# Silu from ScalarE's table in the expert pairs, weighed on GpSimd, one product on VectorE

## The chip, the cores and the metric

One core of one Trainium2 chip. The metric is the device time of one execution in microseconds, from the profiler, as the median of several runs.

## The reference, cut to what matters

x is (1, 2048, 256) in fp32. One adaLN block: a layer norm with modulation, a Mamba layer (in_proj, causal convolution of 4 taps, x_proj, softplus of delta, a selective scan with 16 states, a gate, out_proj), a residual, a second norm, and a mixture of 64 experts (top 8) with one shared expert.

```python
logits = x @ gate_w.T
topv, topi = jax.lax.top_k(logits, 8)
rw = jax.nn.softmax(topv, axis=-1)
W = jnp.zeros((N, E)).at[jnp.arange(N)[:, None], topi].set(rw)
gu = jnp.einsum('nh,eih->nei', x, gu_w)          # 64 experts, gate and up 64 wide each
gate, up = (gu[..., :I], gu[..., I:])
inter = jax.nn.silu(gate) * up
inter_w = inter * W[:, :, None]
out = jnp.einsum('nei,ehi->nh', inter_w, dp_w)
sh_inter = jax.nn.silu(x @ sh_gate_w.T) * (x @ sh_up_w.T)
out = out + jax.nn.sigmoid(x @ sh_gate1_w.T) * (sh_inter @ sh_down_w.T)
```

In the scan, per step: state = exp(dt * A) * state + (dt * u) * B, y = sum over states of state * C.

## The kernel before, in words

**Stages.** The 2048 tokens are four chunks of T = 512. The program has five stages, p = 0 to 4: stage p runs the scan of chunk p (p up to 3) and the experts of chunk m = p - 1 (p from 1). Everything is fp32; features lie on the partitions, tokens along the free dimension. A stage has BODIES = 8 bodies of SLOTS = 4 quarters, 32 quarters in all. A quarter (i, c) holds two scan units (e = 0 and 1) of 128 channels by 512 tokens, and from i = 1 on one pair of experts j = (i - 1) * 4 + c, 28 of them. The last five pairs (28 to 32, LATE) come behind the quarters, without a scan; pair 32 is the shared expert alone (rows_of gives it 64 partitions). Between the quarters piece(k) puts small parts of other work: the router, the Mamba gate, and the front part of the next chunk (norm, in_proj, taps, x_proj, delta), which only stages 0 to 2 have.

**Order.** Each engine has its own program, written out by hand, and runs it in order; semaphores join them.

- ScalarE, a quarter (L638 to 648): copy_b in even quarters (L586, b to PSUM), Exp of unit 0 (decay, L578), pair_reads (L595), Exp of unit 1, in odd quarters save_carry (L592), then the piece. In stages from 1 on, from body 1, there is one PSUM bank for Exp's result, so each Exp waits for the scan before it (L577). pair_reads makes Tanh of half the gate result from PSUM into act (L599), then copies the up result from PSUM into up_w (L602, up_read).
- VectorE, a quarter (L1015 to 1028): d_bu (inputs, L875), scan of unit 0 (L889), pair_gate (L898: (tanh + 1) * gate, back into the gate bank), scan of unit 1, pair_weigh (L922: gate bank times up_w, into inter), then the piece. The shared pair has an operation more (shared_up, L905) and weighs by itself (L917). gating (L941) ends a scan stage; behind it come out_proj on TensorE, residual, norm and router.
- GpSimd, a quarter (L483 to 485): weigh_up (L467: up_w times the weights w_rep, in place), prod = states * C (L453), y += prod (L459).
- TensorE, a quarter (its quarter function): gate_up(j + 1), then down(j - 1), then the piece. gate_up (L1151 to 1180) waits until pair j - 1 of its j has been made, computes gate in one of two banks, then up in the single bank 2, ahead of which it waits for up_read. down (L1182) sums into two banks. Late pairs are interleaved with out_proj by hand: gate_up 29, down 27, gate_up 30, down 28, attn_out (L1225), down 29, gate_up 31, down 30, gate_up 32, and so on.
- SyncE issues the loads: w_gu four slots ahead (load_gate_up waits for up_ready of pair j - 4), w_down, w_rep, b_rep and c_repl.

**Tanh form.** Silu(g) = 0.5 * g * (1 + tanh(g / 2)). The 0.5 is folded into the routing weights (L987 and L994). In VectorE's pair:

```python
v.scalar_tensor_tensor(dst, act[rows, q, :], 1.0, gate_ps[q][rows, :], ALU.add, ALU.mult)
...
dve.wait_ge(act_ready, j + m * PAIRS + 1)
dve.wait_ge(upw_ready, j + m * (PAIRS - 1) + 1)
v.tensor_tensor(inter[:, q, :], gate_ps[q][:], up_w[:, q, :], ALU.mult).then_inc(inter_ready, 1)
```

Of the kernel before, what the change touches and what calls it, by code (L numbers as in the profile page):

```python
# [24 lines left out]
P = 128  # L25


def adaln_mamba_moe(nc, x_in, in_proj, conv_w, conv_b, x_proj, dt_proj, dt_b, a_log, d_skip,
# [7 lines left out]
    ALU = mybir.AluOpType  # L36
# [33 lines left out]
    with ctx:  # L70
        def sb(name, shape, dt=fp32):
            return ctx.enter_context(nc.sbuf_tensor(name, shape, dt))

        def sem(name):
            return ctx.enter_context(nc.semaphore(name))
# [60 lines left out]
        d_diag = w_rep[:, :, 0:P]  # L136
        act = sb("act", [P, 2, T])
        inter = sb("inter", [P, 2, T])
        up_w = sb("up_w", [P, 2, T])
        o_fm = tmp_b[:, 0:KH, :]  # L140

        logits = sb("logits", [P, TT, E + 1])
# [95 lines left out]
        pair_done = [sem(f"pair_done{i}") for i in range(SLOTS)]  # L238
        gate_ready = sem("gate_ready")
        up_ready = sem("up_ready")  # L240
        up_read = sem("up_read")
        upw_ready = sem("upw_ready")
        th_ready = sem("th_ready")
        act_ready = sem("act_ready")
        product_ready = sem("product_ready")
        inter_ready = sem("inter_ready")
# [179 lines left out]
        def _(pool):  # L426
# [35 lines left out]
            def weigh_up(m, j, s, arrivals):  # L462

                q = s % 2
                pool.wait_ge(wrep_arrived[s], (arrivals + m * LOADS[s]) * 32)
                pool.wait_ge(up_read, j + m * (PAIRS - 1) + 1)
                nc.gpsimd.tensor_tensor(up_w[:, q, :], up_w[:, q, :], w_rep[:, s, :], ALU.mult) \  # L467
                    .then_inc(upw_ready, 1)

            make_dtu(0)  # L470
# [26 lines left out]
        def _(sca):  # L497
# [97 lines left out]
            def pair_reads(m, j, q):  # L595
                sca.wait_ge(inter_ready, j + m * PAIRS - 1 + 2 * FREE)
                sca.wait_ge(up_ready if is_shared(j) else gate_ready, j + m * PAIRS + 1)
                rows = rows_of(j)
                nc.scalar.activation(act[rows, q, :], gate_ps[q][rows, :], ACT.Tanh, scale=0.5).then_inc(th_ready, 1)  # L599
                if not is_shared(j):  # L600
                    sca.wait_ge(up_ready, j + m * PAIRS + 1)
                    nc.scalar.activation(up_w[:, q, :], up_ps[:], ACT.Copy).then_inc(up_read, 1)  # L602

            def outputs(m):

# [77 lines left out]
        def _(dve):  # L683
# [206 lines left out]
                                     carry[:, d, bass.ds(i * HALVES + hf, 1)], ALU.mult, ALU.add) \  # L890
                    .then_inc(scan_done, 1)

            def pair_gate(m, j, q):

                dve.wait_ge(th_ready, j + m * PAIRS + 1)
                rows = rows_of(j)
                dst = act[rows, q, :] if is_shared(j) else gate_ps[q][:]
                v.scalar_tensor_tensor(dst, act[rows, q, :], 1.0, gate_ps[q][rows, :], ALU.add, ALU.mult) \  # L898
                    .then_inc(act_ready, 1)

            def shared_up(m, j, q):

                rows = rows_of(j)
                dve.wait_ge(act_ready, j + m * PAIRS + 1)
                v.tensor_tensor(up_ps[rows, :], act[rows, q, :], gate_ps[q][SH:2 * SH, :], ALU.mult) \  # L905
                    .then_inc(product_ready, 1)

            def pair_weigh(m, j, s, arrivals):

                q = s % 2  # L910
                o = (s + 2) % SLOTS
                dve.wait_ge(pair_done[o], arrivals + m * LOADS[o] - (1 if s < 2 else 0) + FREE)
                if is_shared(j):
                    rows = rows_of(j)
                    dve.wait_ge(wrep_arrived[s], (arrivals + m * LOADS[s]) * 32)
                    dve.wait_ge(product_ready, m + 1)
                    v.tensor_tensor(inter[rows, q, :], up_ps[rows, :], w_rep[rows, s, :], ALU.mult) \  # L917
                        .then_inc(inter_ready, 1)
                else:
                    dve.wait_ge(act_ready, j + m * PAIRS + 1)  # L920
                    dve.wait_ge(upw_ready, j + m * (PAIRS - 1) + 1)
                    v.tensor_tensor(inter[:, q, :], gate_ps[q][:], up_w[:, q, :], ALU.mult).then_inc(inter_ready, 1)  # L922

            def finish(m):

# [42 lines left out]
            def router(p, k):  # L968

                if k == 0:  # L970
                    dve.wait_ge(logits_ready, p + 1)
                    post_step(v.tensor_copy(logits[:].rearrange("p t e -> p (t e)"),
                                            logits_ps[:, 0:TT * (E + 1)]))
                    post_sync()
                    for t in range(TT):
                        post_step(v.max(top8[:, t, :], logits[:, t, 0:E]))
                    post_sync()
                    v.tensor_scalar(neg_max[:], top8[:, :, 0], -1.0, None, ALU.mult).then_inc(negmax_ready, 1)
                    for t in range(TT):
                        post_step(v.match_replace(knocked[:, t, :], top8[:, t, :], logits[:, t, 0:E], -3.0e38))  # L980
                    post_sync()
                    post_step(v.tensor_tensor(knocked, knocked, logits[:, :, 0:E], ALU.not_equal))
                elif k == 1:
                    dve.wait_ge(e_val_ready, p + 1)
                    post_sync()
                    post_step(v.tensor_tensor(e_val, e_val, knocked, ALU.mult))
                    post_step(v.tensor_scalar(w_tok[:, :, E:E + 1], sh_th[:], 1.0, 0.25, ALU.add, ALU.mult))  # L987
                    post_sync()
                    post_step(v.tensor_reduce(e_sum[:], e_val, AX.X, ALU.add))
                    post_sync()  # L990
                    post_step(v.reciprocal(e_sum[:], e_sum[:]))
                    post_sync()
                    for t in range(TT):
                        last = v.tensor_scalar(w_tok[:, t, 0:E], e_val[:, t, :], e_sum[:, t:t + 1], 0.5,  # L994
                                               ALU.mult, ALU.mult)
                    last.then_inc(wtok_ready, 1)

            def late_pair(m, j):
                pair_gate(m, j, j % 2)
                if is_shared(j):  # L1000
                    shared_up(m, j, j % 2)
                pair_weigh(m, j, j % SLOTS, j // SLOTS + 1)
# [8 lines left out]
            for p in range(CH + 1):  # L1011
# [3 lines left out]
                def quarter(i, c):  # L1015
                    pair = moe and not (isinstance(i, int) and i == 0)
                    j = (i - 1) * SLOTS + c
                    if scan:
                        inputs(p, i, c)
                        if not moe and (i > 0 or c > 0):  # L1020
                            beside(i * SLOTS + c - 1)
                        unit(p, i, c, 0)
                    if pair:
                        pair_gate(m, j, c % 2)
                    if scan:
                        unit(p, i, c, 1)
                    if pair:
                        pair_weigh(m, j, c, i)
# [38 lines left out]
        def _(pe):  # L1067
# [88 lines left out]
            def gate_up(m, j, s, arrivals):  # L1156
# [16 lines left out]
                    return  # L1173
                for ps, o, done in ((gate_ps[q], 0, gate_ready), (up_ps, P, up_ready)):
                    if o and not (isinstance(j, int) and j == 0):
                        pe.wait_ge(up_read, j + m * (PAIRS - 1))
                    for k in range(KH):
                        last = mm(ps[:], w_gu[:, s, k * 2 * P + o:k * 2 * P + o + P], h_moe[:, k, :],  # L1178
                                  start=(k == 0), stop=(k == KH - 1))
# [216 lines left out]
```

## Time and profile before

| | |
|---|---|
| median of 3 runs | 1263.36 us (1262.41 to 1265.26) |
| profiled execution | 1263.25 us, its span 1261.4 us |
| mean granted TensorE clock | 0.908 |
| TensorE busy | 1016.9 us (81%), 2400 matmuls |
| VectorE busy | 939.7 us (75%), 1123 instructions |
| GpSimd busy | 721.8 us (57%), 366 instructions |
| ScalarE busy | 482.6 us (38%), 859 instructions |
| DMA | 129.45 MB, mean 103 GB/s |

How to read it: busy times are per engine over the whole span, so the shares mix the stages. PE is TensorE, DVE VectorE, ACT ScalarE, POOL GpSimd, SP SyncE; L578 is line 578 of the kernel. In brackets stands the engine's idle time ahead of an instruction and what ended it. The stages lie at about 0 to 58 us (front of chunk 0), 58 to 250 (p = 0), 250 to 545 (p = 1), 545 to 845 (p = 2), 845 to 1075 (p = 3) and 1075 to 1261 (p = 4).

### The profile page before, as it was taken

Reading aid. Unit: us, or ns where it says so; the run is one execution under the profiler, and the core shown is the slowest. Engines: PE = TensorE matmul, PEld = TensorE weight load, DVE = VectorE, ACT = ScalarE, POOL = GpSimd, SP = SyncE. Lnnn points to the kernel's source line nnn. Section 1 sums busy time; section 2 is a strip of 40 time slices with the busy share of each in tenths; the row PEclk is TensorE's granted clock in tenths of the full one; section 3 lists DMA queues with packets and bytes.
Section 4 is the critical chain, followed back from the end, with each engine's and each line's share of the span. In section 5 each row is a group of like instructions: output and inputs, shape, how many; then the busy total and the mean of one; then the engine's idle time right before and its main releaser. Section 6 shows DMA issues by size and latency. Waiting matters only on the chain.

```text
span 1261.4 us, 10583 instructions
## 1 busy us (share of the span) xinstructions
PE 1016.9 (81%) x2400; PEld 448.7 (36%) x2400; DVE 939.7 (75%) x1123; ACT 482.6 (38%) x859; POOL 721.8 (57%) x366
## 2 busy tenths in 40 slices
PE   8457466766977996875886997785989989999998
PEld 4122122432423432432332433352333335444443
DVE  6688878699899779689899878869888886322222
ACT  3535255142523572143433473333444442222221
POOL 0234354255956996445875997636999993122221
PEclk9888688978987997997897998898999999999999
DMA  4111112133432542143342444233545542334441
GB/s 139 52 48 52 33 50 53 45 110 92 129 105 82 144 135 80 59 125 100 111 114 80 120 139 126 67 96 105 151 151 160 147 133 84 117 126 130 127 125 63
DMA packets 84497, 129.45 MB, mean 103 GB/s; under 512 B 11740, under 2 KB 32860, under 8 KB 84324
## 3 DMA queue, kind: packets, MB, share of 16 engines
q1 hardware_dynamic: 84144, 128.41, 34.3%
q10 hardware_dynamic: 308, 0.54, 0.1%
q8 instruction: 16, 0.26, 0.1%
q14 instruction: 29, 0.24, 0.1%
HBM read 126.01 MB, written 2.90 MB: 102 GB/s over the span
## 4 chain that ended last, share of the span: by engine, by line
PE 20%; DVE 12%; POOL 12%; issue 10%; ACT 2%; DMA 1%; SPq 0%; POOLq 0%; DVEq 0%; ACTq 0%
PE bank L1178 10%; POOL prod L453 7%; PE bank L1189 6%; POOL up_w L467 4%; DVE states L889 4%; DVE d_bu L875 2%; PE bank L1225 2%; DVE tmp_a L828 2%; ACT bank L578 1%; POOL y L459 1%; DVE inter L922 1%; PE bank L1170 1%; DVE x_norm L733 0%; PE bank L1243 0%; SPq L361 0%
## 5 line engine op out<-in xcount | busy, mean ns | idle before, releaser
L1178 PE MATMUL bank<-h_moe,w_gu 128*128 128x512 f32 x1024 | 501.9, 634 | 98.4 <-DVE inter L922 91.8
L453 POOL TENSOR_TENSOR prod<-states,c_repl 128x1024 f32<-128x1024 f32 x128 | 302.3, 2362 | 258.9 <-DVE states L889 248.0
L889 DVE TENSOR_TENSOR_SCAN states<-bank,carry,d_bu 128x512 f32<-128x512 f32 x256 | 323.6, 1278 | 40.1 <-ACT bank L578 23.3
L1178 PEld LDWEIGHTS bank<-h_moe,w_gu 128*128 128x128 f32 x1024 | 202.3, 203 | 383.1 <-issue 329.9
L578 ACT ACTIVATE bank<-dt,a_neg 128x512 f32<-128x512 f32 x256 | 173.6, 685 | 315.3 <-DVE states L889 315.3
L467 POOL TENSOR_TENSOR up_w<-up_w,w_rep 128x512 f32<-128x512 f32 x128 | 171.5, 1340 | 194.0 <-ACT up_w L602 173.1
L1189 PE MATMUL bank<-inter,w_down 128*128 128x512 f32 (+1 forms) x528 | 248.3, 593 | 1.4 <-DVE inter L917 1.4
L459 POOL TENSOR_TENSOR y<-y,prod 128x1024 f32<-128x1024 f32 x96 | 233.4, 2432 | 12.2 <-POOL prod L453 1.6
L875 DVE TENSOR_TENSOR d_bu<-dtu,bank 128x1024 f32<-128x1024 f32 x128 | 155.0, 1211 | 44.7 <-issue 28.0
L922 DVE TENSOR_TENSOR inter<-bank,up_w 128x512 f32<-128x512 f32 x128 | 87.7, 685 | 126.1 <-POOL up_w L467 125.1
L1189 PEld LDWEIGHTS bank<-inter,w_down 128*128 128x128 f32 (+1 forms) x528 | 99.7, 190 | 124.1 <-issue 123.6
L599 ACT ACTIVATE act<-bank 128x512 f32<-128x512 f32 x132 | 77.2, 585 | 158.9 <-PE bank L1178 146.8
L898 DVE SCALAR_TENSOR_TENSOR bank<-act,bank 128x512 f32<-128x512 f32 x128 | 87.1, 681 | 48.9 <-ACT act L599 48.9
L1112 PE MATMUL bank<-h_attn,w_in 128*128 128x512 f32 x128 | 78.5, 750 | 48.8 <-DVE z_gate L806 34.1
L1206 PE MATMUL bank<-prod,ident 128*128 128x512 f32 x128 | 75.3, 723 | 33.0 <-POOL prod L453 33.0
L602 ACT ACTIVATE up_w<-bank 128x512 f32<-128x512 f32 x128 | 75.7, 591 | 43.4 <-PE bank L1178 43.4
L828 DVE SCALAR_TENSOR_TENSOR tmp_a<-u_raw,w_conv,tmp_a 128x512 f32<-128x512 f32 x48 | 74.2, 1549 | 6.8 <-ACT u_raw L536 5.7
L592 ACT ACTIVATE carry<-states 128x4 f32<-128x4 f32 (+1 forms) x64 | 13.4, 210 | 145.3 <-DVE states L889 145.3
L1112 PEld LDWEIGHTS bank<-h_attn,w_in 128*128 128x128 f32 x128 | 28.1, 234 | 88.4 <-DVE z_gate L806 41.9
L1206 PEld LDWEIGHTS bank<-prod,ident 128*128 128x128 f32 x128 | 27.1, 225 | 78.2 <-POOL prod L453 50.5
L442 POOL TENSOR_TENSOR dtu<-dt,u 128x1024 f32<-128x1024 f32 x8 | 19.8, 2484 | 60.4 <-DVE dt L864 60.4
L586 ACT ACTIVATE bank<-b_rep 128x512 f32<-128x512 f32 x64 | 37.8, 590 | 7.2 <-DVE dt L864 6.2
(128 smaller groups left out, 637.5 us busy)
## 6 DMA issues: line engine op xcount, KB each, us to landing
w_gu<-pair_w SPq DMA_DIRECT2D x132, 256.0 KB, 2.7
w_rep<-w_scratch SPq DMA_DIRECT2D x264, 128.0 KB, 2.8
w_down<-pair_w SPq DMA_DIRECT2D x132, 128.0 KB, 2.1
b_rep<-bc_scratch SPq DMA_DIRECT2D x64, 256.0 KB, 3.8
c_repl<-bc_scratch SPq DMA_DIRECT2D x64, 256.0 KB, 4.4
x_tok<-x_in SPq DMA_DIRECT2D x4, 512.0 KB, 3.4
out_dram<-x_mid SPq DMA_DIRECT2D x4, 512.0 KB, 2.9
w_in<-in_proj SPq DMA_DIRECT2D x1, 1024.0 KB, 6.5
```

Source lines behind the costliest of these rows:

```text
L453: nc.gpsimd.tensor_tensor(prod[:, r], states[:, hf, 2 * r:2 * r + 2, :], c_repl[:, hf:hf + 1, :].to_broadcast([P, 2, T]), ALU.mult).then_i ...
L459: nc.gpsimd.tensor_tensor(y[:, 2 * r:2 * r + 2, :], y[:, 2 * r:2 * r + 2, :], prod[:, r], ALU.add).then_inc(acc_done, 1)
L467: nc.gpsimd.tensor_tensor(up_w[:, q, :], up_w[:, q, :], w_rep[:, s, :], ALU.mult) \
L578: nc.scalar.activation(da_bank(p, i, e)[:], dt[p % 2][:, d, :], ACT.Exp, scale=a_neg[:, d, bass.ds(i * HALVES + c // 2, 1)]).then_inc(da_r ...
L828: ins = v.scalar_tensor_tensor(tmp_a[:, b, :], u_raw[:, b, tap:tap + T], w_conv[:, b, tap:tap + 1], tmp_a[:, b, :], ALU.mult, ALU.add)
L875: v.tensor_tensor(d_bu[:, r], dtu[:, 2 * r:2 * r + 2, :], b_bank(p)[:].rearrange("p (a t) -> p a t", a=1).to_broadcast([P, 2, T]), ALU.mult) \
L889: v.tensor_tensor_scan(states[:, hf, d, :], da_bank(p, i, e)[:], d_bu[:, r, e, :], carry[:, d, bass.ds(i * HALVES + hf, 1)], ALU.mult, ALU ...
L922: v.tensor_tensor(inter[:, q, :], gate_ps[q][:], up_w[:, q, :], ALU.mult).then_inc(inter_ready, 1)
L1112: last = mm(piece_bank(index)[:], w_in[:, kh, b * P:(b + 1) * P], h_attn[:, kh, :], start=(kh == 0), stop=(kh == KH - 1))
L1178: last = mm(ps[:], w_gu[:, s, k * 2 * P + o:k * 2 * P + o + P], h_moe[:, k, :], start=(k == 0), stop=(k == KH - 1))
L1189: last = mm(out_ps[k][:], w_down[rows, s, k * P:(k + 1) * P], inter[rows, s % 2, :], start=False, stop=stop, skip_group_check=True)
L1206: last = mm(bank[2 * r + e][:], ident[:], prod[:, r, e, :], start=False, stop=False, skip_group_check=True)
```

## The change

ScalarE computes Silu of the gate result from PSUM straight into act, and no longer copies the up result. GpSimd multiplies act by w_rep in place, when act is there (act_ready). VectorE's gate operation goes; its one product reads act and the up result in PSUM, and waits for up_ready and upw_ready. So the up bank is held until that product: TensorE's wait ahead of up is now for inter_ready of the pair before. up_w and the semaphores up_read and th_ready go; the factor 0.5 leaves the routing weights. The diff, cut to its core:

```diff
@@ GpSimd, weigh_up
-                pool.wait_ge(up_read, j + m * (PAIRS - 1) + 1)
-                nc.gpsimd.tensor_tensor(up_w[:, q, :], up_w[:, q, :], w_rep[:, s, :], ALU.mult) \
+                pool.wait_ge(act_ready, j + m * PAIRS + 1)
+                nc.gpsimd.tensor_tensor(act[:, q, :], act[:, q, :], w_rep[:, s, :], ALU.mult) \
                     .then_inc(upw_ready, 1)
@@ ScalarE, pair_reads
-                nc.scalar.activation(act[rows, q, :], gate_ps[q][rows, :], ACT.Tanh, scale=0.5).then_inc(th_ready, 1)
-                if not is_shared(j):
-                    sca.wait_ge(up_ready, j + m * PAIRS + 1)
-                    nc.scalar.activation(up_w[:, q, :], up_ps[:], ACT.Copy).then_inc(up_read, 1)
+                nc.scalar.activation(act[rows, q, :], gate_ps[q][rows, :], ACT.Silu).then_inc(act_ready, 1)
@@ VectorE
-            def pair_gate(m, j, q):
-
-                dve.wait_ge(th_ready, j + m * PAIRS + 1)
-                rows = rows_of(j)
-                dst = act[rows, q, :] if is_shared(j) else gate_ps[q][:]
-                v.scalar_tensor_tensor(dst, act[rows, q, :], 1.0, gate_ps[q][rows, :], ALU.add, ALU.mult) \
-                    .then_inc(act_ready, 1)
-
             def shared_up(m, j, q):
                 rows = rows_of(j)
                 dve.wait_ge(act_ready, j + m * PAIRS + 1)
+                dve.wait_ge(inter_ready, j + m * PAIRS + 2 * FREE)
...
                 else:
-                    dve.wait_ge(act_ready, j + m * PAIRS + 1)
+                    dve.wait_ge(up_ready, j + m * PAIRS + 1)
                     dve.wait_ge(upw_ready, j + m * (PAIRS - 1) + 1)
-                    v.tensor_tensor(inter[:, q, :], gate_ps[q][:], up_w[:, q, :], ALU.mult).then_inc(inter_ready, 1)
+                    v.tensor_tensor(inter[:, q, :], act[:, q, :], up_ps[:], ALU.mult).then_inc(inter_ready, 1)
...
-                    post_step(v.tensor_scalar(w_tok[:, :, E:E + 1], sh_th[:], 1.0, 0.25, ALU.add, ALU.mult))
+                    post_step(v.tensor_scalar(w_tok[:, :, E:E + 1], sh_th[:], 1.0, 0.5, ALU.add, ALU.mult))
...
-                        last = v.tensor_scalar(w_tok[:, t, 0:E], e_val[:, t, :], e_sum[:, t:t + 1], 0.5,
-                                               ALU.mult, ALU.mult)
+                        last = v.tensor_scalar(w_tok[:, t, 0:E], e_val[:, t, :], e_sum[:, t:t + 1], None,
+                                               ALU.mult)
@@ TensorE, gate_up
                     if o and not (isinstance(j, int) and j == 0):
-                        pe.wait_ge(up_read, j + m * (PAIRS - 1))
+                        pe.wait_ge(inter_ready, j + m * PAIRS + 2 * FREE)
```

The two calls of pair_gate (late_pair, and between the scans of a quarter) go as well.

## Rows read from the trace of the kernel before

**Rows 1.** Windows: busy time by engine, steady scan stage and expert-only part

```profile
core 0 of [0], span 1261.4 us
core 0: us, PE busy (x) PEld busy (x) DVE busy (x) ACT busy (x) POOL busy (x), PEclk, DMA share, GB/s
876.00:960.00 84.00, 75.01 (x170) 30.71 (x169) 70.41 (x73) 38.09 (x71) 82.37 (x43) 1.00 0.49 149
1090.00:1240.00 150.00, 149.16 (x350) 65.94 (x349) 41.57 (x60) 34.66 (x58) 37.07 (x30) 1.00 0.41 127
```

**Rows 2.** Timeline: start, us, engine, line, operation [idle before]; steady quarter

```profile
890.19 0.69 ACT L578 ACTIVATE bank<-dt,a_neg 128x512 f32<-128x512 f32 x1 [1.35 <-DVE states L889]
...
890.23 2.37 POOL L453 TENSOR_TENSOR prod<-states,c_repl 128x1024 f32<-128x1024 f32 x1
...
890.27 0.69 DVE L922 TENSOR_TENSOR inter<-bank,up_w 128x512 f32<-128x512 f32 x1
...
890.82 0.58 ACT L599 ACTIVATE act<-bank 128x512 f32<-128x512 f32 x1
...
892.13 1.28 DVE L889 TENSOR_TENSOR_SCAN states<-bank,carry,d_bu 128x512 f32<-128x512 f32 x1
...
893.33 0.67 DVE L898 SCALAR_TENSOR_TENSOR bank<-act,bank 128x512 f32<-128x512 f32 x1
...
893.45 0.69 ACT L578 ACTIVATE bank<-dt,a_neg 128x512 f32<-128x512 f32 x1 [1.56 <-DVE states L889]
...
894.17 1.28 DVE L889 TENSOR_TENSOR_SCAN states<-bank,carry,d_bu 128x512 f32<-128x512 f32 x1 [0.17 <-ACT bank L578]
...
895.60 0.58 ACT L586 ACTIVATE bank<-b_rep 128x512 f32<-128x512 f32 x1
...
896.12 0.67 ACT L578 ACTIVATE bank<-dt,a_neg 128x512 f32<-128x512 f32 x1
...
1034.88 2.36 POOL L453 TENSOR_TENSOR prod<-states,c_repl 128x1024 f32<-128x1024 f32 x1
```

**Rows 3.** Timeline of ScalarE: start of the span, and the load for Ln

```profile
0.94 1.28 ACT L501 ACT_TABLE_LOAD   x1 [0.94 <-PEq L1388]
5.72 0.20 ACT L501 ACTIVATE c_th<-c_col 128x2 f32<-128x2 f32 x1 [3.50 <-DMA dtu<-wmod]
...
758.23 0.69 ACT L578 ACTIVATE bank<-dt,a_neg 128x512 f32<-128x512 f32 x1 [1.23 <-DVE states L889]
758.94 1.28 ACT L566 ACT_TABLE_LOAD   x1
760.23 2.00 ACT L566 ACTIVATE tmp_b<-tmp_a 128x1024 f32<-128x1024 f32 x2
```

**Rows 4.** Timeline of ScalarE in a quarter with convolution taps

```profile
652.14 0.69 ACT L578 ACTIVATE bank<-dt,a_neg 128x512 f32<-128x512 f32 x1
...
661.75 0.69 ACT L578 ACTIVATE bank<-dt,a_neg 128x512 f32<-128x512 f32 x1 [7.92 <-DVE states L889]
```

**Rows 5.** Timeline of GpSimd and ScalarE: four quarters with delta pieces

```profile
728.14 2.36 POOL L453 TENSOR_TENSOR prod<-states,c_repl 128x1024 f32<-128x1024 f32 x1
...
746.64 0.69 ACT L578 ACTIVATE bank<-dt,a_neg 128x512 f32<-128x512 f32 x1 [1.22 <-DVE states L889]
...
749.70 0.67 ACT L578 ACTIVATE bank<-dt,a_neg 128x512 f32<-128x512 f32 x1
...
754.72 2.37 POOL L453 TENSOR_TENSOR prod<-states,c_repl 128x1024 f32<-128x1024 f32 x1
```

**Rows 6.** Timeline: VectorE and TensorE at the seam before out_proj

```profile
807.88 0.67 DVE L922 TENSOR_TENSOR inter<-bank,up_w 128x512 f32<-128x512 f32 x1
...
818.86 1.88 PE L1189 MATMUL bank<-inter,w_down 128*128 128x512 f32 x4
...
820.58 7.07 PE L1225 MATMUL bank<-w_out,tmp_c 128*128 128x256 f32 x32
...
1053.84 7.17 PE L1225 MATMUL bank<-w_out,tmp_c 128*128 128x256 f32 x32 [1.37 <-DVE tmp_c L941]
```

More of the change, by code:

```diff
@@ L138, in adaln_mamba_moe @@
         inter = sb("inter", [P, 2, T])
-        up_w = sb("up_w", [P, 2, T])
         o_fm = tmp_b[:, 0:KH, :]
@@ L240, in adaln_mamba_moe @@
         up_ready = sem("up_ready")
-        up_read = sem("up_read")
         upw_ready = sem("upw_ready")
-        th_ready = sem("th_ready")
         act_ready = sem("act_ready")
@@ L993, in router @@
                     for t in range(TT):
-                        last = v.tensor_scalar(w_tok[:, t, 0:E], e_val[:, t, :], e_sum[:, t:t + 1], 0.5,
-                                               ALU.mult, ALU.mult)
+                        last = v.tensor_scalar(w_tok[:, t, 0:E], e_val[:, t, :], e_sum[:, t:t + 1], None,
+                                               ALU.mult)
                     last.then_inc(wtok_ready, 1)
             def late_pair(m, j):
-                pair_gate(m, j, j % 2)
                 if is_shared(j):
@@ L1022, in quarter @@
                         unit(p, i, c, 0)
-                    if pair:
-                        pair_gate(m, j, c % 2)
                     if scan:
```

## The prediction

> **What bounds the kernel now.** I read the windows by stage first. Where experts and scan run together with nothing beside them, GpSimd is busy 82.37 of 84.00 us: it sets the pace. In the last part, which has experts only, TensorE is busy 149.16 of 150.00 us [rows 1]. The change touches three engines, so the timeline of one quarter comes next [rows 2]. A quarter is GpSimd's product, its addition into y and its weighing of the up half, with nothing between: 24 quarters lie between the products at 890.23 and 1034.88, so 6.03 us each. VectorE and ScalarE take turns beside it: Exp at 893.45 starts 0.04 us after the scan of 892.13 has ended, the next scan starts 0.72 us after that Exp's start, and the Exp after it follows that scan by 0.04 us when no b copy comes first. VectorE's gate operation (893.33 to 894.00) lies wholly in the gap in which VectorE must wait for Exp anyway (893.41 to 894.17). I then looked for every table load of ScalarE [rows 3], at a quarter with convolution taps [rows 4], at quarters in which ScalarE has more to do [rows 5], and at the seam in which TensorE turns from pairs to out_proj [rows 6].
>
> **What the edits free.** VectorE loses 128 + 4 gate operations, at the 0.67 us of 893.33 some 89 us of work; ScalarE loses 128 copies like the 0.58 us operation at 895.60, some 75 us. On the path I cost both at zero. In a steady quarter the gate operation hides in Exp's gap and the copy in ScalarE's own wait (1.56 us idle before 893.45) [rows 2]; in a quarter with taps ScalarE stood idle 7.92 us before the Exp that ends VectorE's gap [rows 4]. If that cover were gone (Exp early), 0.67 us a pair would come back. Two exceptions: the very last pair loses one VectorE operation in a bare chain, -0.7 us; and the copies freed in ScalarE-bound quarters are counted inside their term below. GpSimd's weighing and VectorE's product keep shape and operand kinds, so nothing there. The factors 0.25, 0.5 and the dropped 0.5 cost nothing.
>
> **What Silu brings.** No row shows Silu. Its own length is bounded well: 0.58 us, as Tanh at 890.82. What matters is the table. Rows 3 show that the engine holds one set at a time: for Ln it loads (758.94), while Tanh stands between two Exps without a load (890.19, 890.82, 893.45). So Silu costs either nothing, like Tanh, or two loads a pair beside the scan, like Ln: one ahead of Silu, one ahead of the second Exp. That is a choice the rows do not settle; one curved function in three already stands outside, and I hold it much likelier that a fourth does. The Trainium skill (ScalarE: Activation LUTs, Table sets: the hidden batching unit) says that each named set has one expensive anchor, exp's with tanh and relu beside it, and sigmoid and gelu in sets of their own; by it Silu would switch, as I take it.
>
> The price of a load: Exp at 758.23 to load 0.71 us, load to next operation 1.29 us [rows 3]. The Trainium skill (ScalarE: Activation LUTs, What ACT_TABLE_LOAD costs) has about 2.66 us for every switch, load and drain together; the row has 1.29 us from the load's start to Ln's, and the sum goes by the row. By the Trainium skill's figure the time would be the fourth rival's.
>
> Does a load wait with the activation behind it? The first load ran at 0.94 us, though its activation waited for a DMA until 5.72 [rows 3]. So I take loads to run ahead of the wait.
>
> **Sum, term by term.**
>
> (a) Steady quarters. From first Exp to second Exp: 0.71 + 1.29 + Silu 0.60 + 1.29 = 3.89 us (before: 893.45 - 890.19 = 3.26). Second Exp to next first Exp: 0.72 + 1.28 + 0.04 = 2.04 us. Together 5.93 us; every other quarter has the carry and b copies first, 896.12 against the scan's end at 895.45, so 6.60. Mean 6.27 us, which beats GpSimd's 6.03: ScalarE becomes the bound by 0.24 us. Such quarters (the starts of GpSimd's products lie 5.9 to 6.4 us apart, no delta piece near): 27 in the last scan stage, 11 in each of the two before, 49. +11.8 us.
>
> (b) Quarters in which ScalarE has four more operations (delta's pieces). They take 754.72 - 728.14 = 26.58 us for four [rows 5]. With loads each is 3.89 plus 3.06 (746.64 to 749.70), every other one 0.63 more: 29.1 us for four, copies' gain included. Two stages: +5.0 us.
>
> (c) The quarter with Ln is ScalarE's too. One Exp can follow another across a scan in 2.04 us at least, so its first to second Exp grows by at most 3.89 - 2.04 = 1.85 us; I take 1.8. One quarter a stage has a gate's Tanh behind its second Exp (0.6 us, as 890.82). 2 x 1.8 + 3 x 0.6: +5.4 us.
>
> (d) Some 12 quarters in each of two stages are VectorE's, with taps and the like. From Exp at 652.14 to Exp at 661.75 there are 9.6 us [rows 4], and 3.89 fit. 0; without that cover +0.6 each.
>
> (e) The new wait on TensorE. up of pair j+1 now waits until VectorE has made pair j's product, where it waited for ScalarE's copy. Queued behind it are down of j-1, any projection piece, and gate of j+2; ScalarE's Silu of j+2 waits for that last. A set of four matmuls takes 1.72 us (818.86 to 820.58) [rows 6], so gate of j+2 is done 5.2 us after the product; Silu of j+2 comes only 896.12 - 890.27 + 0.71 + 1.29 = 7.9 us after it [rows 2], so this is hidden. Where an x_proj piece (8 matmuls, 3.4 us) stands between, gate is done at 8.6: 0.7 to 0.8 us at each of four such pieces, +3.0 us. SyncE's loads of w_gu wait for up too, but are four slots ahead and not late.
>
> (f) The seam. Before out_proj TensorE must do gate 29, gate 30, up 30 and so on. In the stages before the last scan it starts on them at the product of pair 27 (807.88) and goes without a pause into out_proj at 820.58; up 28 and down 26 were done already. Now these stand behind the product of 27: 2 x 1.72 = 3.4 us more. In the last such stage 1.37 us of TensorE's idle time stands ahead of out_proj at 1053.84, so 2.1 us. 3.4 + 3.4 + 2.1: +8.9 us.
>
> (g) Expert-only part. TensorE's round is 3 x 1.72 = 5.16 us a pair; from gate's end Silu (0.58), weighing (what two operations of 2.37 leave of 6.03, so 1.3) and product (0.69) take 2.6 us, and up of the next pair is due 5.16 us after it. Hidden, and no Exp stands between, so no loads. Its start pays: up 1 behind product 0 (+1.7), and one load ahead of the router's Exp (+1.3). With the end's -0.7: +2.3 us.
>
> (h) Exp at the start of two scan stages now needs a load, between 0 and 1.29 us each as ScalarE waits there or not; the middle, rounded down: +1.0 us.
>
> Sum: 11.8 + 5.0 + 5.4 + 3.0 + 8.9 + 2.3 + 1.0 = 37.4 us. The profiled execution took 1263.25 us with a span of 1261.4, 0.1 us below the median of 1263.36, so no correction: 1263 + 37 = **1300 us**, +3%. With (a) between 0.1 and 0.4 us a quarter, (d) up to 0.6, (e) and (f) between 4 and 20 us, this case has 1283 to 1320.
>
> **Rivals.**
>
> First: Silu switches, but the load stands behind the wait, so that Exp's load begins only when the scan is over. For: only one load in this trace shows which. Then a steady quarter is product to scan 1.86, scan 1.28, 0.04 + 1.29 + 0.72, scan 1.28, 0.12: 6.6 us, +0.56 x 49 = 27; each of 24 VectorE quarters gains a gap of 1.29 us, +31; the terms (b) to (h) 25. 1263 + 83 = 1346 us.
>
> Second: Silu shares Exp's set. No loads. (a), (b), (c), (h) vanish, the freed copies give back about 2 us in (b), (f) stays at 8.9, of (g) 1.0, (e) nothing. 1263 + 8 = 1271 us.
>
> Third, on the other side: no loads, and the freed VectorE time reaches the path in the quarters that VectorE sets. Place: the 24 quarters of (d); price 0.67 us each, 16 us, and 0.7 at the end; it decides if the second Exp is ready before the first scan ends, so that the gate operation and not Exp was the last. Rows 2 speak against: Exp starts after the scan, in one bank. 1263 - 17 = 1246 us.
>
> Fourth: each load costs twice, as if the engine stood still for another 1.29 us. Then 6.47 + 2.04 = 8.51 and 9.18 us a quarter, mean 8.84: +2.81 x 49 = 138, some 22 in (b), some 25 elsewhere. About 1448 us. Rows 3 speak against it: Ln starts 1.29 us after its load's start, and the load 0.02 us after the Exp's end. In the Trainium skill (ScalarE: Activation LUTs, What ACT_TABLE_LOAD costs) the second half is a drain of about 1.38 us.
>
> **Chances.** Forecast 0.60; load behind the wait 0.18; shared set 0.12; faster 0.05; double price 0.03; 0.02 unnamed. The range 1266 to 1356 takes in the forecast (0.60), nearly all of the first rival (0.16) and most of the second (0.08). A difference of 0.2% (2.5 us) is about what can be told from none here. Faster 0.05; within 0.2% 0.03; slower 0.92, all of it with loads or the seam.
>
> **What would show each step.** ScalarE's load count: 9 before; now 84 x 2 + some 7, about 184, each 1.28 us, first ones directly before Silu and Exp; ScalarE busy (482.6 in the table above) - 75 + 175 x 1.28, about 630 us; VectorE (939.7) about 850. Steady quarters at 6.03 us would refute (a), 6.6 would be the first rival, 8.8 the fourth. A load that starts right after Silu, while the scan still runs, confirms its place. GpSimd should show an idle gap of about 0.2 us a quarter that ends at a scan; TensorE's up should be released by VectorE's product; out_proj should start later, after the product of pair 27, by 3.4 us; the expert-only part should still show TensorE without pauses. The prediction is wrong if no load stands before Silu, or if up's wait makes Silu late in the steady quarters.

## The result, and the profile after

The changed kernel takes 1339.71 us (median of 4 runs, 1338.09 to 1340.83) against 1262.88 us (1261.39 to 1265.26): a ratio of 1.0606, interval 1.0585 to 1.0626. It is slower by 77 us. The direction was forecast and the time lies inside the range, but 37 us were forecast: the main sum was half of what came.

From the profile's page after, its span, the busy line, and groups with count, busy time, mean and idle time before:

```profile
span 1337.4 us, 10476 instructions
...
PE 1029.7 (77%) x2394; PEld 449.4 (34%) x2400; DVE 865.0 (65%) x991; ACT 648.7 (49%) x906; POOL 721.5 (54%) x366
...
L883 DVE TENSOR_TENSOR_SCAN states<-bank,carry,d_bu 128x512 f32<-128x512 f32 x256 | 323.6, 1278 | 161.0 <-ACT bank L575 144.5
...
L575 ACT ACT_TABLE_LOAD x90 | 115.5, 1283 | 12.4 <-DVE states L883 11.1
...
L596 ACT ACT_TABLE_LOAD x88 | 112.9, 1283 | 3.4 <-PE bank L1162 1.3
```

There are 184 loads (9 before): 90 ahead of Exp, 88 ahead of Silu, and 6 elsewhere, each 1.283 us. The count is the forecast one. ScalarE is busy 648.7 us instead of 482.6 (about 630 forecast), VectorE 865.0 instead of 939.7 (about 850 forecast). VectorE's scans now wait 144.5 us for Exp, a wait that was 23.3 us before. The loss by stages, read from the starts of GpSimd's products and of out_proj (all numbers from the timelines of both kernels):

```
from .. to                                      before    after   change   forecast
stage 0 up to the first product of stage 1      257.70   256.80     -0.9        0
32 quarters, stage 1 (first to last product)    256.48   274.59    +18.1     +9.0
32 quarters, stage 2                            257.14   273.91    +16.8     +9.0
32 quarters, stage 3                            195.61   219.93    +24.3     +7.1
last product to out_proj, three stages           30.66    32.78     +2.1     +8.9
out_proj to the next first product, 1 and 2      56.25    65.89     +9.6     +1.0
out_proj of stage 3 to the end                  207.56   213.50     +5.9     +2.3
```

Within a stage the intervals between products show the split. In stage 2, quarters with taps are unchanged to 0.02 us (12.07 and 12.08, 11.90 and 11.89, 12.66 and 12.67). Plain quarters alternate 5.97 and 6.57. But stage 3, from its fourth body on (quarter 12 of 32, where its loop begins), runs at 6.74 and 7.35 to 7.6.

**Where a load stands.** ScalarE's timeline in an unrolled quarter of stage 2, and then the timeline of three engines in the loop of stage 3:

```profile
690.95 0.69 ACT L575 ACTIVATE bank<-dt,a_neg 128x512 f32<-128x512 f32 x1
691.65 1.28 ACT L596 ACT_TABLE_LOAD   x1
692.95 0.60 ACT L596 ACTIVATE act<-bank 128x512 f32<-128x512 f32 x1
693.56 1.28 ACT L575 ACT_TABLE_LOAD   x1
699.28 0.69 ACT L575 ACTIVATE bank<-dt,a_neg 128x512 f32<-128x512 f32 x1 [4.43 <-DVE states L883]
```

Exp, load, Silu, load, and then 4.43 us of idle time before the second Exp: the load for Exp ran ahead of its wait, at 693.56, while the scan was still to come. This is the place that I took from the first load of the trace before. The load costs nothing here.

```profile
982.58 0.67 ACT L575 ACTIVATE bank<-dt,a_neg 128x512 f32<-128x512 f32 x1
...
983.27 1.28 ACT L596 ACT_TABLE_LOAD   x1
...
984.28 1.28 DVE L883 TENSOR_TENSOR_SCAN states<-bank,carry,d_bu 128x512 f32<-128x512 f32 x1 [0.33 <-DVE d_bu L869]
...
984.57 0.60 ACT L596 ACTIVATE act<-bank 128x512 f32<-128x512 f32 x1
...
985.68 1.28 ACT L575 ACT_TABLE_LOAD   x1 [0.51 <-DVE states L883]
...
986.97 0.69 ACT L575 ACTIVATE bank<-dt,a_neg 128x512 f32<-128x512 f32 x1
...
987.80 1.28 DVE L883 TENSOR_TENSOR_SCAN states<-bank,carry,d_bu 128x512 f32<-128x512 f32 x1 [2.23 <-ACT bank L575]
...
989.16 2.36 POOL L450 TENSOR_TENSOR prod<-states,c_repl 128x1024 f32<-128x1024 f32 x1 [1.34 <-DVE states L883]
```

Here the load for Exp starts at 985.68, 0.12 us after the scan of 984.28 has ended (985.56), and Exp 1.29 us later. It lies in the chain from scan to scan. The next scan starts at 987.80, 2.24 us after the last one's end, where the gap was 0.76 us before [rows 2]. GpSimd's product of 989.16 begins 7.35 us after the one before it. The whole trace says the same: of the 84 loads that stand between a pair's Silu and the second Exp beside a scan, 64 start directly behind Silu, and the 20 that do not are those of the loop's 20 quarters.

**An x_proj piece behind the up bank's wait**, timeline of stage 2 after:

```profile
739.63 3.60 PE L1130 MATMUL bank<-u,w_xp 128*128 128x512 f32 x8
...
741.57 2.35 POOL L450 TENSOR_TENSOR prod<-states,c_repl 128x1024 f32<-128x1024 f32 x1
...
743.26 0.60 ACT L540 ACTIVATE dt_low<-bank 128x512 f32<-128x512 f32 x1 [1.60 <-PE bank L1130]
...
744.44 1.22 DVE L869 TENSOR_TENSOR d_bu<-dtu,bank 128x1024 f32<-128x1024 f32 x1 [2.00 <-ACT bank L583]
...
750.31 2.37 POOL L450 TENSOR_TENSOR prod<-states,c_repl 128x1024 f32<-128x1024 f32 x1 [2.06 <-DVE states L883]
```

TensorE's piece ends at 743.2, and ScalarE's copy of its result waits 1.60 us for it. Behind that copy, in ScalarE's order, stand the b copy (VectorE's d_bu waits 2.00 us for it) and the next Exp with its loads. The products are 8.74 us apart. In the kernel before, the same copy waited for nothing, and they were 6.04 apart:

```profile
715.59 0.58 ACT L543 ACTIVATE dt_low<-bank 128x512 f32<-128x512 f32 x1
```

**A quarter with delta pieces**, ScalarE's timeline after:

```profile
772.17 0.21 ACT L589 ACTIVATE carry<-states 128x4 f32<-128x4 f32 x1 [1.35 <-DVE states L883]
...
772.29 0.67 ACT L546 ACTIVATE tmp_a<-bank,b_dt 128x512 f32<-128x512 f32 x1
...
774.71 0.58 ACT L583 ACTIVATE bank<-b_rep 128x512 f32<-128x512 f32 x1
...
775.23 0.67 ACT L575 ACTIVATE bank<-dt,a_neg 128x512 f32<-128x512 f32 x1
```

The pieces begin behind save_carry, which waits for the second scan (2.04 us after the second Exp's start), and the first Exp begins only behind the pieces and the b copy.

**Between out_proj and the next stage**, timeline after, then before:

```profile
872.77 4.65 POOL L439 TENSOR_TENSOR dtu<-dt,u 128x1024 f32<-128x1024 f32 x2
...
872.86 2.27 DVE L717 TENSOR_TENSOR newton<-rstd 128x4 f32<-128x4 f32 x1
...
875.16 2.27 DVE L719 SCALAR_TENSOR_TENSOR newton<-newton,var_eps 128x4 f32<-128x4 f32 x1
```

```profile
832.32 0.16 DVE L725 SCALAR_TENSOR_TENSOR newton<-newton,var_eps 128x4 f32<-128x4 f32 x1
...
834.86 4.73 POOL L442 TENSOR_TENSOR dtu<-dt,u 128x1024 f32<-128x1024 f32 x2
```

Two of the norm's tiny operations (128 by 4 elements) take 2.27 us each where they take 0.16, exactly while GpSimd makes delta times u. Before, these products began 14.3 us after out_proj, when the norm was all but over (its last operation ended at 835.04); now they begin 12.6 us after it, in its middle.

**Start of the expert-only part**, timeline after, then before:

```profile
1160.78 0.69 DVE L909 TENSOR_TENSOR inter<-act,bank 128x512 f32<-128x512 f32 x1 [9.79 <-POOL act L464]
...
1161.52 3.78 PE L1162 MATMUL bank<-h_moe,w_gu 128*128 128x512 f32 x4 [6.96 <-DVE inter L909]
...
1165.82 3.19 PE L1069 MATMUL bank<-zeros_bf 128*128 128x512 bf16 x14
...
1168.84 3.60 PE L1162 MATMUL bank<-h_moe,w_gu 128*128 128x512 f32 x8
...
1172.28 1.88 PE L1173 MATMUL bank<-inter,w_down 128*128 128x512 f32 x4
```

```profile
1087.33 3.19 PE L1085 MATMUL bank<-zeros_bf 128*128 128x512 bf16 x14
...
1090.53 0.69 DVE L922 TENSOR_TENSOR inter<-bank,up_w 128x512 f32<-128x512 f32 x1 [5.26 <-POOL up_w L467]
...
1094.87 1.88 PE L1189 MATMUL bank<-inter,w_down 128*128 128x512 f32 x4
```

From product 0 (1160.78) to the first down (1172.28) there are 11.5 us; before they were 4.3 us (1090.53 to 1094.87), as the filler had run ahead of the product. Up of pair 1, the opening of the sums, 14 filler matmuls (1165.82) and then gate and up of pair 2 are all queued behind the wait for product 0. The granted clock has a part in it too: TensorE stood idle for 6.96 us ahead of that up, the granted clock from 1161 to 1163 us was 0.50, which is 1.2 GHz, and up's four matmuls took 3.78 us where gate's four, just before the idle time, had taken 1.88 at a granted clock of 1.00. From there on the round is 5.15 us a pair in both kernels.

### The profile page after: what moved, and what is told of

It reads as the page before. It is cut to its first block and busy times, and to the rows that moved or that the text cites. A ratio compares the mean times of both kernels' runs of the same rounds, so it can differ in the third digit from the quotient of the medians.

```text
span 1337.4 us, 10476 instructions
## 1 busy us (share of the span) xinstructions
PE 1029.7 (77%) x2394; PEld 449.4 (34%) x2400; DVE 865.0 (65%) x991; ACT 648.7 (49%) x906; POOL 721.5 (54%) x366
## 5 line engine op out<-in xcount | busy, mean ns | idle before, releaser
L1162 PE MATMUL bank<-h_moe,w_gu 128*128 128x512 f32 x1024 | 516.2, 638 | 166.8 <-DVE inter L909 165.1
L883 DVE TENSOR_TENSOR_SCAN states<-bank,carry,d_bu 128x512 f32<-128x512 f32 x256 | 323.6, 1278 | 161.0 <-ACT bank L575 144.5
L1162 PEld LDWEIGHTS bank<-h_moe,w_gu 128*128 128x128 f32 x1024 | 198.1, 200 | 448.0 <-DVE inter L909 231.0
L464 POOL TENSOR_TENSOR act<-act,w_rep 128x512 f32<-128x512 f32 x128 | 169.9, 1327 | 209.6 <-ACT act L596 186.7
L1173 PE MATMUL bank<-inter,w_down 128*128 128x512 f32 (+1 forms) x528 | 262.8, 622 | 0.7 <-DVE inter L904 0.7
L909 DVE TENSOR_TENSOR inter<-act,bank 128x512 f32<-128x512 f32 x128 | 86.1, 673 | 181.5 <-PE bank L1173 144.4
L1173 PEld LDWEIGHTS bank<-inter,w_down 128*128 128x128 f32 (+1 forms) x528 | 108.8, 207 | 141.2 <-issue 140.8
L1190 PE MATMUL bank<-prod,ident 128*128 128x512 f32 x128 | 78.4, 749 | 31.9 <-POOL prod L450 31.9
L589 ACT ACTIVATE carry<-states 128x4 f32<-128x4 f32 (+1 forms) x64 | 13.5, 210 | 145.4 <-DVE states L883 145.4
```

The costliest lines, as they stand in the source:

```text
L464: nc.gpsimd.tensor_tensor(act[:, q, :], act[:, q, :], w_rep[:, s, :], ALU.mult) \
L883: v.tensor_tensor_scan(states[:, hf, d, :], da_bank(p, i, e)[:], d_bu[:, r, e, :], carry[:, d, bass.ds(i * HALVES + hf, 1)], ALU.mult, ALU ...
L909: v.tensor_tensor(inter[:, q, :], act[:, q, :], up_ps[:], ALU.mult).then_inc(inter_ready, 1)
L1173: last = mm(out_ps[k][:], w_down[rows, s, k * P:(k + 1) * P], inter[rows, s % 2, :], start=False, stop=stop, skip_group_check=True)
L1190: last = mm(bank[2 * r + e][:], ident[:], prod[:, r, e, :], start=False, stop=False, skip_group_check=True)
```

## The experiments

Theory A: the loads are most of the 77 us. Theory B: the held up bank is. Where one theory had an own part, it has an own letter, explained in the expectation of its run. In the diffs the `.then_inc` at a line's end is left out where it is not changed.

**1. The changed kernel with Tanh for Silu** (it leaves out the multiplication of gate by tanh + 1).

```diff
-nc.scalar.activation(act[rows, q, :], gate_ps[q][rows, :], ACT.Silu)
+nc.scalar.activation(act[rows, q, :], gate_ps[q][rows, :], ACT.Tanh, scale=0.5)
```

> The changed kernel with Tanh in Silu's place, so that no load stands beside the scan; it leaves out the product of tanh and gate, all else is as changed. Theory A (the loads are most of the 77 us): what is left is the held up bank and what follows from it, 6 us in the expert-only part, 2 x 4.5 us of GpSimd's delta products beside VectorE's norm, 1 to 3 us a seam: about 1280 us, steady quarters at 6.03 us. Theory B (the wait for the up bank is most of it): 1310 us or more, steady quarters well above 6.03.

Measured 1292.36 us, ratio 1.0229 (1.0208 to 1.0250). Nine loads, plain quarters at 6.03 us. The structure alone costs 29 us where 17 were expected. A holds: 47 of the 77 us go with the loads. But the rest was undersized: the first x_proj quarter takes 8 us instead of 6, the second 7.85, and out_proj comes 1.3 to 3.6 us later behind the last product.

**2. The kernel before with Silu for Tanh** (the gate operation's result is (silu + 1) times gate).

```diff
-nc.scalar.activation(act[rows, q, :], gate_ps[q][rows, :], ACT.Tanh, scale=0.5)
+nc.scalar.activation(act[rows, q, :], gate_ps[q][rows, :], ACT.Silu)
```

> The kernel before with Silu in Tanh's place and nothing else: VectorE still makes its gate operation, the up copy stays; the result of the gate operation is not the reference's. Theory A: the loads alone bring 2 x 17 us in the unrolled stages and 23 us in the last scan stage, about 1318 us. Theory B: under 1290 us.

Measured 1334.59 us, ratio 1.0579 (1.0541 to 1.0617): 72 us from the loads alone, where 55 were expected. Plain quarters of unrolled code take 6.44 and 7.06 us, 0.48 us more than in the changed kernel: that is the up copy, which now lies in ScalarE's chain. In the loop they take 6.74 and 7.34, as in the changed kernel. So 72 (loads) and 29 (structure) are 24 us more than 77. The change takes the copy out of a chain that the loads made the bound, by an estimate 29 unrolled plain quarters at 0.48 us, 14 us. That longer quarters cover a part of the bank's wait would explain the rest; no run shows that part by itself.

**3. The changed kernel with all bodies written out.**

```diff
-    LAST_BODIES = 3
+    LAST_BODIES = 8
```

> The changed kernel with all 8 bodies of the last two stages written out instead of 3 bodies and a loop. Theory C (in a loop a load stands behind its wait, in unrolled code ahead of it): 20 quarters go from 7.1 to 6.3 us, 1340 - 16 = 1324 us. Rival D (the loop quarters are long for another reason, as TensorE's work or the b copy): 1340 us, and the load still starts after the scan.

Measured 1324.89 us, ratio 1.0502 (1.0473 to 1.0532), 15 us less than the changed kernel. ScalarE's timeline at a place of stage 3 that was in the loop:

```profile
981.96 0.67 ACT L575 ACTIVATE bank<-dt,a_neg 128x512 f32<-128x512 f32 x1
982.65 1.28 ACT L596 ACT_TABLE_LOAD   x1
983.94 0.60 ACT L596 ACTIVATE act<-bank 128x512 f32<-128x512 f32 x1
984.55 1.28 ACT L575 ACT_TABLE_LOAD   x1
985.85 0.69 ACT L575 ACTIVATE bank<-dt,a_neg 128x512 f32<-128x512 f32 x1
987.89 0.69 ACT L575 ACTIVATE bank<-dt,a_neg 128x512 f32<-128x512 f32 x1 [1.35 <-DVE states L883]
```

The load for Exp (984.55) now follows Silu with nothing between, Exp follows the load, and the quarter is 987.89 - 981.96 = 5.93 us, the number that the prediction worked out; with the alternate ones the mean is 6.27. All 84 loads between Silu and Exp beside a scan now start directly behind Silu. C holds: the same program has these loads behind their waits with a loop and ahead of them without.

**4. The kernel before, written out** (the same edit).

> Control for the last: the kernel before, written out in the same way. Both theories: 1263 us within 2 us, as GpSimd sets 6.03 us a quarter in either form.

Measured 1262.16 us, ratio 0.9991 (0.9979 to 1.0003). A loop by itself costs nothing that can be told here; it costs only through the loads.

**5. Delta times u after the norm.**

```diff
                     for signal in dbu_done:
                         pool.wait_ge(signal, p * QUARTERS // HALVES + FREE)
+                    pool.wait_ge(xn2_ready, p)
```

> The changed kernel with one wait more on GpSimd: delta times u of the next chunk starts only when VectorE's norm has been made (xn2_ready). Theory E (GpSimd, freed early because weighing pair 31 no longer waits for its up half, makes these products beside VectorE's tiny norm operations, which then take 2.27 us instead of 0.16): from out_proj to the next stage's first product 33 us become 28, twice: 1340 - 10 = 1330 us. Rival F (these 5 us are TensorE's, by the held up bank): 1340 us or more.

Measured 1331.58 us, ratio 1.0554 (1.0512 to 1.0595), 8 us less than the changed kernel. Timeline of the same place:

```profile
869.23 0.16 DVE L718 TENSOR_TENSOR newton<-rstd 128x4 f32<-128x4 f32 x1
...
869.82 1.38 DVE L728 TENSOR_SCALAR x_norm<-x_mid,mean_var,rstd 128x256 f32<-128x256 f32 x4
...
871.44 4.66 POOL L440 TENSOR_TENSOR dtu<-dt,u 128x1024 f32<-128x1024 f32 x2 [2.26 <-DVE x_norm L728]
```

These two operations are back at 0.16 us, and GpSimd starts after the norm; one other still takes 1.27 us (at 867.93), beside the weighing of pair 31, as in the changed kernel. From out_proj to the next product there are 27.85 us in both stages, 33.0 and 32.9 without this wait. E holds. These 10 us are not wholly seen in the time, because the second x_proj quarter of stage 2 takes 9.84 us here instead of 8.14. Here the freed engine, GpSimd, did the harm: weighing pair 31 no longer waits for up and its copy, so GpSimd is through earlier, and its next work falls on VectorE's chain.

**6. The opening of the sums and the filler ahead of pair 1**, in the expert-only part.

```diff
-                        elif k == SLOTS:
+                        elif k == (SLOTS if scan else SLOTS - 1):
```

> The changed kernel, in the expert-only part alone: opening the two sums and the 14 matmuls that keep TensorE busy stand ahead of gate and up of pair 1 instead of behind. Theory G (the 7 us lost at that part's start are up of pair 1 plus this filler, both queued behind the wait for product 0): the filler's 4 us come back, 1336 us. Rival: they overlap something else and the time stays at 1340.

Measured 1334.60 us, ratio 1.0562 (1.0544 to 1.0580). That part is 209.63 us instead of 213.50: 3.9 us, as G says. Product 0 is 7.7 us ahead of the first down, not the 4.3 of the kernel before: up of pair 1 still waits for product 0, and TensorE, idle for 2.55 us ahead of it, is granted 0.73 from 1160 to 1163 us.

**7. The wait for the up bank alone, in the kernel before.**

```diff
-                        pe.wait_ge(up_read, j + m * (PAIRS - 1))
+                        pe.wait_ge(inter_ready, j + m * PAIRS + 2 * FREE)
```

> The kernel before with one edit: TensorE's wait ahead of up is for the product of the pair before, not for ScalarE's copy. Theory H (the held bank costs at x_proj pieces, at the seams and at the start of the expert-only part, nothing in steady quarters): 2 x 4 + 3 x 2 + 6, about 1283 us, without stretched norm operations as the weighing still waits for the up copy. Rival: it costs nothing by itself, 1265 us, and the 29 us of the Tanh form come from GpSimd's earlier start.

Measured 1287.71 us, ratio 1.0185 (1.0167 to 1.0203), 23 us. From out_proj to the next first product there are 27.23 us in both stages: no stretched norm, as the weighing still waits for the copy. The quarters cost 8.6, 8.1 and 3.5 us (in stage 2 the x_proj ones take 8.06 and 8.08 instead of 6.04 and 5.98, and the last quarter 13.5 instead of 10.8), the expert-only part 7.1. H holds, with the last quarter undersized.

**8. Silu without the gate operation, the up half still copied and weighed.**

```diff
-v.tensor_tensor(inter[:, q, :], gate_ps[q][:], up_w[:, q, :], ALU.mult)
+v.tensor_tensor(inter[:, q, :], act[:, q, :], up_w[:, q, :], ALU.mult)
```

with pair_gate and its calls removed, Silu into act, and the factor 0.5 gone from the weights.

> The kernel before with Silu into act, VectorE's gate operation gone, the up half still copied by ScalarE and weighed by GpSimd, so the up bank is freed early. Against the run with Silu and the gate operation (1335 us). Theory (VectorE's freed time lies in the gap before Exp and is worth nothing): 1333 us. Rival (it reaches the path in the quarters that VectorE sets): 1318 us.

Measured 1352.98 us, ratio 1.0715 (1.0689 to 1.0741): neither. With 132 VectorE operations fewer it is 18 us slower than run 2. Groups by line of this run, and then of run 10, which differs in one operand:

```profile
L453 POOL TENSOR_TENSOR prod<-states,c_repl 128x1024 f32<-128x1024 f32 x128 | 325.2, 2541 | 307.3 <-DVE states L889 294.7 <-PE bank L1203 12.1
...
L922 DVE TENSOR_TENSOR inter<-act,up_w 128x512 f32<-128x512 f32 x128 | 127.3, 995 | 168.2 <-POOL up_w L467 167.4
```

```profile
L453 POOL TENSOR_TENSOR prod<-states,c_repl 128x1024 f32<-128x1024 f32 x128 | 301.8, 2358 | 315.7 <-DVE states L889 303.4 <-PE bank L1203 12.2
...
L922 DVE TENSOR_TENSOR inter<-bank,up_w 128x512 f32<-128x512 f32 x128 | 86.4, 675 | 172.3 <-POOL up_w L467 164.5 <-ACT bank L599 7.8
```

The product with both operands in SBUF takes 0.995 us in the mean, with one in PSUM 0.675; GpSimd's product beside it 2.54 instead of 2.36. The mean hides two sizes: 108 of the 128 take 0.66 to 0.69 us, as in run 10, and 19 take 2.7 to 2.8 us. All of these 19 start 0.05 to 0.18 us after a GpSimd operation and end 0.55 us after it, so the operation is not slower by itself: the later one waits for the earlier. Every quarter with taps got 0.35 to 0.8 us longer, which neither theory had. The Trainium skill (GPSIMD Engine Reference, 1. Specifications) says that GpSimd's SBUF interfaces are shared with VectorE and that there is contention with VectorE instructions with two SBUF inputs. By that rule the norm's stretched operations in the changed kernel, which run 5 removed, and this product are one thing; the traces agree, with 2.27 against 0.16 us and 2.7 to 2.8 against 0.67.

**9. Repairs 3, 5 and 6 together.**

> The changed kernel with three repairs at once: all bodies written out, delta times u after the norm, and the opening of the sums ahead of pair 1. If the three causes are separate, their gains add up: 1340 - 15 - 8 - 5 = 1312 us. What would be left over the kernel before, some 49 us, is loads in unrolled code and the held bank. If they overlap: 1318 us or more.

Measured 1312.22 us, ratio 1.0380 (1.0355 to 1.0406). The gains add up (15 + 8 + 5 by their medians), so the three causes are separate.

**10. As 8, with Silu written back into the gate bank.**

```diff
-nc.scalar.activation(act[rows, q, :], gate_ps[q][rows, :], ACT.Silu)
+nc.scalar.activation(act[rows, q, :] if is_shared(j) else gate_ps[q][:], gate_ps[q][rows, :], ACT.Silu)
...
-v.tensor_tensor(inter[:, q, :], act[:, q, :], up_w[:, q, :], ALU.mult)
+v.tensor_tensor(inter[:, q, :], gate_ps[q][:], up_w[:, q, :], ALU.mult)
```

> As the run with Silu, the up copy and no gate operation (1353 us), but ScalarE writes Silu back into the gate bank, so that VectorE's product reads one operand from PSUM again and not both from SBUF. Theory I (that run lost by its operands: 0.99 us a product instead of 0.67, and GpSimd's product beside it 2.7 instead of 2.36; the freed gate operation is worth about nothing): 1331 to 1335 us, VectorE's quarters at 12.07 us as before. Rival J (the missing gate operation itself moved work into a collision): 1345 us or more.

Measured 1334.76 us, ratio 1.0564 (1.0542 to 1.0586): the time of run 2, 1334.59. I holds. 128 gate operations of 0.68 us, 87 us of VectorE's work, are worth nothing that can be measured.

**11. Silu in the expert-only part alone**, the rest as before.

```diff
-                nc.scalar.activation(act[rows, q, :], gate_ps[q][rows, :], ACT.Tanh, scale=0.5).then_inc(th_ready, 1)
+                if m == CH - 1:
+                    nc.scalar.activation(act[rows, q, :] if is_shared(j) else gate_ps[q][:], gate_ps[q][rows, :],
+                                         ACT.Silu).then_inc(act_ready, 1)
+                else:
+                    nc.scalar.activation(act[rows, q, :], gate_ps[q][rows, :], ACT.Tanh, scale=0.5).then_inc(th_ready, 1)
```

with the gate operation and the factors 0.5 and 0.25 kept for the other stages only.

> The kernel before, with Silu (into the gate bank) and without the gate operation in the expert-only part alone, where no Exp stands between; the up copy stays. The last pair's chain is one VectorE operation of 0.7 us shorter, and the one ahead of it too, but TensorE sets that: 1263 - 1 us, at the edge of what can be told. Rival: the loads there reach the path: 1265 us.

Measured 1263.39 us, ratio 1.0003 (0.9990 to 1.0016). In the profile the part is 206.33 us instead of 207.56, the two short chains at its end, but no difference shows in the times. No version here beats the kernel before.

**12. TensorE's order turned, up first.**

```diff
-                        gate_up(m, (i - 1) * SLOTS + c + 1, t, i + (1 if t == 0 else 0))
+                        if not isinstance(i, int) or i > 1 or c > 0:
+                            gate_up(m, (i - 1) * SLOTS + c, c, i, (1,))
+                        gate_up(m, (i - 1) * SLOTS + c + 1, t, i + (1 if t == 0 else 0), (0,))
```

where the last argument picks up (1) or gate (0), with the late pairs written out to match. So up of pair j + 1, which waits for product j, comes one quarter later in TensorE's order, and the down and the piece that were queued behind it now stand ahead of it.

> The changed kernel with TensorE's order turned: in each quarter up of pair j (which must wait for product j - 1), then gate of j + 1, down of j - 1 and the piece, so that nothing is queued behind the wait that could have run ahead of it. Theory H: the x_proj quarters give back 2 us each (four), the seams about 2, the start of the expert-only part 4: about 1327 us; what is left are the loads and GpSimd's early delta products. Rival (the queueing behind the wait is covered by ScalarE's loads): 1338 us.

Measured 1324.80 us, ratio 1.0492 (1.0470 to 1.0513), 15 us less than the changed kernel. Timeline of the same x_proj piece as above:

```profile
726.89 3.60 PE L1130 MATMUL bank<-u,w_xp 128*128 128x512 f32 x8
...
733.67 0.58 ACT L540 ACTIVATE dt_low<-bank 128x512 f32<-128x512 f32 x1
...
733.68 2.37 POOL L450 TENSOR_TENSOR prod<-states,c_repl 128x1024 f32<-128x1024 f32 x1
...
740.66 2.36 POOL L450 TENSOR_TENSOR prod<-states,c_repl 128x1024 f32<-128x1024 f32 x1 [0.89 <-DVE states L883]
```

ScalarE's copy (733.67) waits for nothing now, and the products are 6.98 us apart instead of 8.74. Quarters of stages 1 and 2 give back 6.2 and 4.4 us, the expert-only part 3.8, the way from the last product to out_proj 1.6 in all. H holds.

## Why the prediction was half right

**Right, as shown.** That Silu needs loads, their number and their price of 1.29 us (184 forecast, 184 counted). The steady quarter of unrolled code: 5.93 and 6.60 forecast, 5.96 and 6.57 measured. Zero in the quarters that VectorE sets, with loads in ScalarE's idle time. The freed gate operation worth nothing (run 10), the freed copy worth its 0.5 us only where the loads had made ScalarE the bound (run 2). An expert-only round of 5.15 us without loads. Term (c): the quarter with Ln grew by 2.2 us in each stage, 1.8 forecast. The double price (fourth rival) is refuted by Exp 1.29 us after its load's start.

**The step that failed: the load's place.** From one row, "I take loads to run ahead of the wait". It does in unrolled code. In stage 3's loop, 20 of the 49 steady quarters, it runs behind it, so both my forecast and my first rival were true, each in its part of one kernel. Term (a) had 6.5 us for stage 3 and the 32 quarters lost 24.3; run 3 gave 15 us back by the time, 16.9 in the quarters (1.0 of it the same edit gives without loads, run 4). The row that I used belongs to straight code, while at_quarters shows the loop. In the loop the rival's size was off too: 6.6 us forecast, 6.74 and 7.4 measured, as the b copy's quarters were left out of its sum.

**Term (e) was mis-sized, because it looked at one reader only.** I looked who waits for gate of j + 2 and found Silu in time. But ScalarE's copy of the piece's own result waits too, and the b copy and the next Exp stand behind that. Forecast 0.75 us each; in run 7, without loads, the four x_proj quarters lost 1.6 to 2.1 us each.

**Term (b)** had 7.58 us for every other delta quarter; it is 8.99. I let the pieces follow the second Exp, but in those quarters save_carry stands first and waits for the scan, 2.04 us instead of 0.63. 1.41 us, twice a stage, 5.6 us in all.

**Missed altogether: what GpSimd does earlier.** 5.1 us twice (run 5). The trace of before showed these products right behind the norm; a weighing that waits for less moves them into it. That trace showed the price too: at 588.84 a 128x4 operation of the norm takes 2.20 us beside GpSimd's addition into y.

**Term (g)** forgot the filler queued behind the new wait: 3.9 us (run 6). It also had up of pair 1 at 1.7 us, where it took 3.78 at the lower clock, and 1.3 us for the load ahead of the router's Exp, where product 0 came only 0.2 us later behind out_proj (36.9 us instead of 36.7). **Term (f)** was too large: 8.9 forecast, while out_proj came 2.1 us later behind the last product and the last quarter took 0.7, 0.7 and 1.7 us more, 5.2 in all. **Term (h)** put 1.0 us on the starts of two stages; with GpSimd's early products out of the way (run 5) out_proj to the next first product is 27.85 us instead of 29.02 and 27.23, so no loss shows there.

Left open: ratio and medians settle the causes above to some 2 us each. The second x_proj quarter took 10.11 us in stage 1 and 8.14 in stage 2. The trace puts most of that on ScalarE's copy of the piece's result, which waits 2.42 us in stage 1 and 0.73 in stage 2, as TensorE's piece starts 1.1 us ahead of GpSimd's product there and 2.8 us here. With TensorE's order turned both quarters are 7.04. Why the piece starts later in one stage was not tried. What in the loop makes the load stand behind was not tried apart from the loop itself.

## What to carry to other kernels

A function from another table costs by where its loads stand: in idle time nothing (the 12 us quarters here), in a chain 1.29 us each. A loop can put a load into the chain although the straight code does not. Before handing an accumulator's release to a later reader, list all that is queued behind the new wait, including pieces whose results a third engine copies; put independent work ahead of the work that waits (the filler in run 6; the down and the piece in run 12). And when a wait gets shorter on one engine, look what it does next and beside whom.

## What was not expected of the hardware

- A VectorE operation of 128 by 4 elements took 2.27 us instead of 0.16 beside a GpSimd product of 2.33 us; each of two did so, one per product. A third took 1.26 us beside the weighing of 1.27.
- A VectorE product of 128 by 512 with both operands in SBUF took 2.7 to 2.8 us in 19 cases of 128, each of which started just behind a GpSimd operation, and 0.66 to 0.69 in 108 (mean 0.995); with one operand in PSUM the mean was 0.675.
- The same activation's table load ran ahead of its wait in straight code and behind it in a loop: a gap of 4.43 us after the load there, 0.12 us between scan and load here; 64 of 84 loads the one way, the loop's 20 the other.
